# A top-4 router rebuilt from fewer VectorE operations and placed between the steps of a layer norm

## The diff under test

The four largest logits are no longer found by index. `match_replace` overwrites the eight values of a list in the row of logits (four of them are a low constant that stands in four pad columns, the other four are the largest logits), and an unequal comparison with the logits gives the mask. The row numbers plus one are masked and a MAX8 takes the four largest of them, from which one is subtracted; places therefore count from 1. The shares are written once, into the row; the packed copy that is turned for the bias sums is made by ScalarE, twice for the whole kernel (`pack_shares`), instead of by VectorE for each tile. The order of VectorE's list is another: `without_top` and `chosen_mask` stand before `residual2`, and `chosen_rows`, `slots` and `indices` of skew 5 stand between the steps of the residual's statistics.

```diff
@@ -41,6 +41,8 @@
 HIDDEN = NEG * 4.0
 POOL_SETUP = 24
 TABLE_STEPS = 18
+LOWEST, TAKEN = -3.0e38, -2.0e38
+PAD = 8 - K
 KEEP_OK, BV_OK, AL_OK, WVO_OK, VO_OK, TURNED_OK, KT_OK, SETUP_DVE = 2, 4, 5, 6, 8, 13, 14, 15
 RAMP = 4
 BIAS = 2
...
@@ -489,14 +489,15 @@
             pool.tensor_copy(sid[:], sid_i[:]).then_inc(c_pool, 1)
             pool.tensor_copy(x_all[:, :, HOME], home_i[:]).then_inc(c_pool, 1)
             pool.wait_ge(c_pool, 20)
-            pool.tensor_scalar(carry[:], iota16[:], float(CAP), 0.0, ALU.mult, ALU.add).then_inc(c_pool, 1)
+            pool.tensor_scalar(carry[:], iota16[:], float(CAP), 1.0, ALU.mult, ALU.add).then_inc(c_pool, 1)
             pool.memset(zeros[:], 0.0).then_inc(c_pool, 1)
             pool.iota(spare_i[:], [[1, SLOT // P]], base=TOKENS, channel_multiplier=SLOT // P).then_inc(c_pool, 1)
             pool.memset(b2s[:], 0.0).then_inc(c_pool, 1)
-            pool.memset(shares[:], 0.0).then_inc(z_ok, 1)
             pool.wait_ge(c_pool, 24)
             pool.tensor_copy(zeros[:, :, HOME], spare_i[:]).then_inc(z_ok, 1)
             pool.memset(vb[:], 0.0).then_inc(mask_ok, 1)
+            pool.memset(lg[:, :, E:E + PAD], LOWEST).then_inc(low_ok, 1)
+            pool.memset(mx8[:, :, 0:PAD], LOWEST).then_inc(low_ok, 1)
 
             pool.wait_ge(c_dve, KEEP_OK)
             pool.tensor_scalar(hide[:], keep[:], -1.0, -HIDDEN / HALF, ALU.add, ALU.mult).then_inc(mask_ok, 1)
...
@@ -850,9 +851,9 @@
                 mm.then_inc(cot, 1)
 
             def turn_shares(half, bank):
+                pe.wait_ge(sh_in, half + 1)
                 for b in range(B):
-                    a = b * TPB + half * 4
-                    mm = pe.transpose(ps[:, bank, b * P:(b + 1) * P], shares[:, a:a + 4], ident[:])
+                    mm = pe.transpose(ps[:, bank, b * P:(b + 1) * P], shares[:, half, b], ident[:])
                 mm.then_inc(sh_pe, 1)
 
             def bias_sums(half, bank):
...
@@ -873,7 +874,6 @@
                 mm.then_inc(cy, 1)
                 if isinstance(t, int) and t == NT - 1:
                     pe.wait_ge(csub, done(NT - 1))
-                    pe.wait_ge(lst, done(NT // 2 - 1))
                     turn_shares(0, 0)
 
             def turn_x2(t, p, k):
...
@@ -925,7 +925,6 @@
             pe.wait_ge(cqc, done(NT - 1))
             pe.wait_ge(lgb, done(NT - 1))
             pe.wait_ge(x2t, done(NT - 1))
-            pe.wait_ge(lst, done(NT - 1))
             turn_shares(1, 6)
             bias_sums(1, 4)
             pe.wait_ge(tb_dve, TABLE_STEPS)
...
@@ -1088,7 +1087,12 @@
 
             def neg_max(t, p, k):
                 act.wait_ge(l8, done(t))
-                act.activation(lmax[:, p:p + 1], mx8[:, p, 0:1], ACT.Copy, scale=-1.0).then_inc(lmx, 1)
+                act.activation(lmax[:, p:p + 1], mx8[:, p, PAD:PAD + 1], ACT.Copy, scale=-1.0).then_inc(lmx, 1)
+
+            def pack_shares(half):
+                act.wait_ge(lsh, done(half * (NT // 2) + NT // 2 - 1))
+                act.activation(shares[:, half].rearrange("p b (a e) -> p b a e", e=2 * E),
+                               x_all[:].rearrange("p (b a) c -> p b a c", b=B)[:, :, half * 4:half * 4 + 4, D:RW], ACT.Copy).then_inc(sh_in, 1)
 
             def turned_shares(half, bank):
                 act.wait_ge(sh_pe, half + 1)
...
@@ -1358,34 +1365,25 @@
             def logits_out(t, p, k):
                 dve.wait_ge(lg_ps, done(t))
                 dve.wait_ge(lex, freed(t))
-                dve.tensor_tensor(lg[:, p], ps[:, 5, LG:LG + E], rb[:], ALU.add).then_inc(lgb, 1)
+                dve.tensor_tensor(lg[:, p, 0:E], ps[:, 5, LG:LG + E], rb[:], ALU.add).then_inc(lgb, 1)
 
             def largest(t, p, k):
 
                 dve.wait_ge(lgb, done(t))
                 dve.wait_ge(lws, freed(t))
                 dve.sem_inc(passed, 1)
-                dve.max(mx8[:, p], lg[:, p]).then_inc(l8, 1)
-
-            def chosen(t, p, k):
+                dve.max(mx8[:, p, PAD:PAD + 8], lg[:, p, 0:E]).then_inc(l8, 1)
+
+            def without_top(t, p, k):
+
                 dve.wait_ge(l8, done(t))
                 dve.sem_inc(passed, 1)
-                dve.max_index(ix8[:, p], mx8[:, p], lg[:, p]).then_inc(li8, 1)
-
-            def chosen_float(t, p, k):
-                dve.wait_ge(li8, done(t))
-                dve.tensor_copy(ixf[:, p], ix8[:, p, 0:K]).then_inc(lif, 1)
-
-            def one_hot(t, p, k):
-                dve.wait_ge(lif, done(t))
-                dve.tensor_tensor(oh[:, p], iota16[:].unsqueeze(1).broadcast_to([P, K, E]),
-                                  ixf[:, p].unsqueeze(2).broadcast_to([P, K, E]), ALU.is_equal).then_inc(loh, 1)
+                dve.match_replace(rest[:, p], mx8[:, p, 0:8], lg[:, p], TAKEN).then_inc(lrest, 1)
 
             def chosen_mask(t, p, k):
-                dve.wait_ge(loh, done(t))
+                dve.wait_ge(lrest, done(t))
                 dve.wait_ge(pos_ps, freed(t))
-                with nc.allow_low_precision(reason="a sum of zeros and at most a one is exact"):
-                    dve.tensor_reduce(mk[:, p], oh[:, p].rearrange("p r e -> p e r"), AX.X, ALU.add).then_inc(lmk, 1)
+                dve.tensor_tensor(mk[:, p], rest[:, p, 0:E], lg[:, p, 0:E], ALU.not_equal).then_inc(lmk, 1)
 
             def share_sum(t, p, k):
                 dve.wait_ge(lws, done(t))
...
@@ -1394,8 +1392,6 @@
             def all_shares(t, p, k):
                 dve.wait_ge(lwi, done(t))
                 dve.wait_ge(lex, done(t))
-                dve.scalar_tensor_tensor(shares[:, ds(p * TPB + k, 1), 0:E].rearrange("p a e -> p (a e)"), lexp[:, p], winv[:, p:p + 1],
-                                         f(mk[:, p]), ALU.mult, ALU.mult).then_inc(lst, 1)
                 dve.scalar_tensor_tensor(x_all[:, ds(p * TPB + k, 1), D:D + E].rearrange("p a e -> p (a e)"), lexp[:, p], winv[:, p:p + 1],
                                          f(mk[:, p]), ALU.mult, ALU.mult).then_inc(lsh, 1)
...
@@ -1409,23 +1405,25 @@
                 dve.wait_ge(pos_ps, done(t))
                 dve.tensor_tensor(carry[:], ps[:, 6, D + E:D + 2 * E], carry[:], ALU.add).then_inc(lcar, 1)
 
-            def pick_rows(t, p, k):
+            def chosen_rows(t, p, k):
+
                 dve.wait_ge(lpos, done(t))
-                dve.tensor_tensor(ohp[:, p], oh[:, p], pos[:, p].unsqueeze(1).broadcast_to([P, K, E]), ALU.mult).then_inc(lohp, 1)
+                dve.tensor_tensor(posm[:, p], pos[:, p], f(mk[:, p]), ALU.mult).then_inc(lpm, 1)
 
             def slots(t, p, k):
-                dve.wait_ge(lohp, done(t))
-                dve.tensor_reduce(slotf[:, p], ohp[:, p], AX.X, ALU.add).then_inc(lsl, 1)
+                dve.wait_ge(lpm, done(t))
+                dve.sem_inc(passed, 1)
+                dve.max(at8[:, p], posm[:, p]).then_inc(lat, 1)
 
             def indices(t, p, k):
-                dve.wait_ge(lsl, done(t))
-                dve.tensor_copy(idx[:, ds(t, 1), :].rearrange("p a r -> p (a r)"), slotf[:, p]).then_inc(lidx, 1)
+                dve.wait_ge(lat, done(t))
+                dve.tensor_scalar(idx[:, ds(t, 1), :].rearrange("p a r -> p (a r)"), at8[:, p, 0:K], -1.0, None, ALU.add).then_inc(lidx, 1)
 
             dve.wait_ge(ld_b2, 16 * 7)
-            pipeline(dve, NT, [(3, head_inv), (5, rows_of), (3, head_norm), (5, next_rows), (5, pick_rows), (5, slots), (5, indices),
-                               (1, head_max), (4, logits_out), (4, largest), (1, sub_max), (3, residual2), (4, chosen), (3, stats2),
-                               (4, chosen_float), (3, aggr2), (4, one_hot), (3, var2), (4, chosen_mask), (4, share_sum), (4, all_shares),
-                               (3, norm2)])
+            dve.wait_ge(low_ok, 2)
+            pipeline(dve, NT, [(3, head_inv), (3, head_norm), (5, rows_of), (5, next_rows), (1, head_max), (4, logits_out), (4, largest),
+                               (1, sub_max), (4, without_top), (4, chosen_mask), (3, residual2), (5, chosen_rows), (3, stats2), (5, slots),
+                               (3, aggr2), (5, indices), (3, var2), (4, share_sum), (4, all_shares), (3, norm2)])
 
 
             m = [0]
```

More of the change, by code:

```diff
@@ L153, in decoder_layer @@
         idx = sb("idx", [P, NT, K], U32)
-        shares = sb("shares", [P, NT, 2 * E])
+        shares = sb("shares", [P, 2, B, 4 * 2 * E])
         b2s = sb("b2s", [P, D])
@@ L219, in decoder_layer @@
         x2T = sbe("x2T", [P, 2, KD, P])
-        lg = sbe("lg", [P, 2, E])
+        lg = sbe("lg", [P, 2, E + 8 - K])
+        rest = sbe("rest", [P, 2, E + 8 - K])
         lmax = sbe("lmax", [P, 2])
@@ L223, in decoder_layer @@
         top = sbe("top", [P, 2, K])
-        mx8 = sbe("mx8", [P, 2, 8])
-        ix8 = sbe("ix8", [P, 2, 8], U32)
-        ixf = sbe("ixf", [P, 2, K])
+        mx8 = sbe("mx8", [P, 2, 8 - K + 8])
+        at8 = sbe("at8", [P, 2, 8])
         wsum = sbe("wsum", [P, 2])
         winv = sbe("winv", [P, 2])
-        oh = sbe("oh", [P, 2, K, E])
         mk = sbe("mk", [P, 2, E], F32R)
```

(24 more changed lines are left out.)

## The program it belongs to

```python
x = _layernorm(x + _L0_attn_ref(x, ...))
x = _layernorm(x + _L0_xattn_ref(x, ctx_1024, ctx_1024, mask_BxS2_ik0, ...))
x = _layernorm(x + _L0_ffn_ref(x, ...))

def _L0_ffn_ref(hidden_states, router_w, router_b, w1, b1, w2, b2):
    E = 16
    K = 4
    logits = hidden_states @ router_w + router_b
    probs = jax.nn.softmax(logits, axis=-1)
    topw, topi = jax.lax.top_k(probs, K)
    topw = topw / jnp.sum(topw, axis=-1, keepdims=True)
    combine = jnp.sum(jax.nn.one_hot(topi, E, dtype=hidden_states.dtype) * topw[..., None], axis=2)
    ...
    def body(acc, expert):
        w1e, b1e, w2e, b2e, ce = expert
        hmid = jax.nn.gelu(x @ w1e + b1e, approximate=False)
        return (acc + (hmid @ w2e + b2e) * ce[:, None], None)
```

## Baseline

| what | before |
|---|---|
| time, median of 3 (lowest to highest) | 632.03 us (630.23 to 636.09) |
| profiled execution: time, span | 633.45 us, 631.7 us |
| granted TensorE clock over the span | 0.91 of full |
| TensorE matmuls busy | 552.2 us, 87% of the span |
| VectorE busy | 421.9 us, 67%, 973 instructions |
| ScalarE busy | 334.1 us, 53% |
| GpSimd busy | 288.8 us, 46% |
| residual of tile 0 to that of tile 15 (cross-attention stage) | 182.0 to 316.6 us |
| first expert's transposes on TensorE | 340.82 us |

### Profiler output for the unedited kernel

The page is one execution under the profiler, slowest core; times in us unless marked ns, Lnnn a source line. Parts: engine busy times, 40 slices in busy tenths (PEclk is TensorE's granted clock), DMA queues, the critical chain, the costliest instruction groups (busy, mean ns, idle before and its releaser), DMA issues. The chain is left out here.

```text
span 631.7 us, 14566 instructions
## 1 busy us (share of the span) xinstructions
PE 552.2 (87%) x4048; PEld 512.2 (81%) x4048; DVE 421.9 (67%) x973; ACT 334.1 (53%) x650; POOL 288.8 (46%) x264
## 2 busy tenths in 40 slices
PE   6999999999599999999645899999999999999700
PEld 5979988888488787877534899999999999999600
DVE  2646666556568667657462887888888888888326
ACT  2433333333245344344224778777787878787504
POOL 5641111111203554434660146776577776676733
PEclk9999999999999789768655899999999999999955
DMA  8799999700001312213238799999999999998477
GB/s 282 262 385 385 385 386 384 271 0 1 0 2 38 110 56 94 68 40 108 86 129 283 267 253 259 251 260 259 254 267 260 264 258 263 260 244 235 52 185 238
DMA packets 91834, 127.70 MB, mean 202 GB/s; under 512 B 6736, under 2 KB 62992, under 8 KB 91808
## 3 DMA queue, kind: packets, MB, share of 16 engines
q1 hardware_dynamic: 76320, 107.22, 51.1%
q0 software_dynamic: 14592, 19.93, 15.9%
q10 hardware_dynamic: 896, 0.23, 0.2%
HBM read 62.58 MB, written 64.78 MB: 202 GB/s over the span
## 5 line engine op out<-in xcount | busy, mean ns | idle before, releaser
L602 POOL DMA_INDIRECT expert_sum<-yb,home_row x80 | 166.1, 2076 | 106.7 <-DVE home_row L1512 84.5
L345 PE MATMUL ps<-gT_h,w_h 128*128 128x256 f32 x320 | 95.2, 297 | 1.8 <-issue 1.3
L345 PE MATMUL ps<-w_h,h_h 128*128 128x256 f32 x320 | 90.7, 283 | 1.2 <-DVE h_l L1505 1.2
L346 PE MATMUL ps<-gT_l,w_h 128*128 128x256 f32 x320 | 91.7, 287 | 0.0
L347 PE MATMUL ps<-gT_h,w_l 128*128 128x256 f32 x320 | 91.7, 287 | 0.0
L346 PE MATMUL ps<-w_l,h_h 128*128 128x256 f32 x320 | 90.6, 283 | 0.0
L347 PE MATMUL ps<-w_h,h_l 128*128 128x256 f32 x320 | 90.5, 283 | 0.0
L1505 DVE TENSOR_TENSOR h_l<-hf,h_h 128x1024 fp32r<-128x1024 f32 x40 | 49.0, 1226 | 37.7 <-ACT h_h L1156 33.6
L558 POOL DMA_INDIRECT expert_rows<-x_all,idx x64 | 63.5, 992 | 21.6 <-issue 16.9
L1149 ACT ACTIVATE hf<-ps,b1s 128x256 f32<-128x256 f32 x160 | 62.9, 483 | 9.6 <-PE ps L347 9.2
L345 PEld LDWEIGHTS ps<-gT_h,w_h 128*128 128x128 f32 x320 | 62.6, 196 | 2.4 <-issue 1.5
(11 more groups left out here) (238 smaller groups left out, 1347.4 us busy)
## 6 DMA issues: line engine op xcount, KB each, us to landing
expert_rows<-zeros SPq DMA_DIRECT2D x32, 1152.0 KB, 14.4
w1f<-in_L_ffn_w SPq DMA_DIRECT2D x40, 512.0 KB
w2f<-in_L_ffn_w SPq DMA_DIRECT2D x40, 512.0 KB
xg<-expert_rows SPq DMA_DIRECT2D x40, 288.0 KB
total<-expert_sum SPq DMA_DIRECT2D x16, 256.0 KB, 5.9
x_all<-in_x SPq DMA_DIRECT2D x8, 256.0 KB, 7.1
expert_sum<-x_all SPq DMA_DIRECT2D x8, 256.0 KB
expert_sum<-total SPq DMA_DIRECT2D x4, 512.0 KB
```

The costliest lines, as they stand in the source:

```text
L345: pe.matmul(o, ah, bh, start=first, stop=False)
L346: pe.matmul(o, ah, bl, start=False, stop=False)
L602: pool.indirect_dma_start(out=sums[p], out_offset=bass.IndirectOffsetOnAxis(ap=home_row[:, p, c:c + 1], axis=0), in_=yb[:, p, c], in_offse ...
```

## Measured

New time over old: 1.0072, so slower.

| what | before | after |
|---|---|---|
| time, median of 25 runs (lowest to highest) | 632.78 us (625.51 to 637.20) | 638.40 us (629.81 to 646.08) |
| profiled execution: time, span | 633.45 us, 631.7 us | 634.49 us, 632.7 us |
| VectorE busy, instructions | 421.9 us, 973 | 413.6 us, 925 |
| first expert's transposes on TensorE | 340.82 us | 342.84 us |

The changed kernel is slower: the ratio is 1.0072, 95% interval 1.0042 to 1.0102, and the medians differ by 5.6 us. The ratio leaves out runs more than 1.5% above the shortest of their kernel and the medians leave out none, so the two can differ, most of all where a group has one very short run. The profiled execution of the changed kernel is one of its shorter ones, so its span shows less of the loss than the medians do.

A forecast was written before the change was run, and what follows sets the result against it. The prediction took TensorE to set the pace in the cross-attention stage. Its terms, -1.3 - 0.6 + 2.3 + 0.3, summed to about +0.7 us; it forecast 632.6 us, range 628 to 637.

The forecast's parts named there:

- TensorE sets the pace, and nearly all that VectorE saves becomes idle time: Cross-attention stage: TensorE busy 7.96 of 8 us; VectorE's saving, 13 us over 16 tiles, nearly all becomes idle time.
- Shorter list between residual and norm: VectorE's list there hardly shorter; 1 to 1.5 us regained of TensorE's 3.2 us waiting for the normalized tile.
- Two sends in front of the root: Pipeline end, GpSimd: two 1.27 us sends delay tile 15's root to near 320.6, its normalized tile by 2 to 2.5 us.
- for tile 14 a stall covers most: One step before the pipeline's end: the same delay by sends, mostly covered by a stall of all engines.
- Tile 15's own chain 0.6 us shorter: End of the pipeline: tile 15's chain from logits to mask gets about 0.6 us shorter.
- ScalarE's packing up to 1 us: Before the last bias sums: ScalarE's packing adds up to 1 us; 0.3 us in the sum.
- the -1.3 us for the steps: Gain between residual and norm in the cross-attention steps, 1 to 1.5 us, entered in the sum as -1.3 us.
- the +2.3 us for the end: Pipeline end: loss of 2 to 2.5 us from sends ahead of tile 15's root, entered in the sum as +2.3 us.

## Afterwards

### Why the prediction was wrong

The prediction gave 632.6 us, range 628 to 637, and took the change for nearly neutral (its sum, +0.7 us on 632.03, gives 632.7). The changed kernel measured 638.40 us against 632.78 us. The main cause is the order of VectorE's list, not the new operations. The kernel before with nothing but its list reordered as in the change took 638.55 us, against 631.93 us of before in the same group of runs. The new operations in the old order took 631.67 us, against 632.31 us of before (ratio 0.9962, 0.9931 to 0.9993). The order costs time in two places: the mask of the chosen experts now stands ahead of the residual in every step, and the row numbers of a tile now come behind the residual of a later one, so that at the end of the pipeline GpSimd sends rows before it takes the root for which all engines wait.

1. **TensorE sets the pace, and nearly all that VectorE saves becomes idle time.** Right that VectorE's saving is worth little: the new operations are 13 us shorter in sum, as forecast, VectorE's busy time fell by 8.3 us (421.9 to 413.6; neighbouring small operations overlap in the trace), and the new operations in the old order gave 0.6 us by the medians. Wrong was to conclude from the busy times that the steps have slack. TensorE was busy for 7.96 of 8 us, but it is also one link of a ring: head maxima, subtraction, residual, statistics, root on GpSimd, normalized tile on VectorE, its transposes on TensorE, scores of a later tile, head maxima. In the full-clock step before, TensorE went on to the transposes without a wait, and the tile was there only just in time (written from 198.33 to 198.74, transposed from 198.79). With two operations more in the ring TensorE waited 0.30 us for the tile in each such step, although VectorE's busy time in 8 us had fallen from 7.06 to 5.97 us.

2. **Shorter list between residual and norm: 1 to 1.5 us gained.** This is the first step that failed, in its sign. The list between residual and norm was looked at, but not that the replacement and the mask now stand ahead of the residual, right behind the subtraction. They moved the residual back by 0.35 us, and the step at full clock went from 7.12 to 7.39 us. With only these two operations moved behind the variance, where VectorE waits for the root, the step was 7.04 us again and the time 634.75 us. With them left there and the row numbers put back alone it stayed at 7.40 us. VectorE did have idle time in front of the residual in the kernel before (15.0 us over ten residuals, up to 3.1 us each, waiting for TensorE), but in other steps. In the full-clock step the residual followed the subtraction without a gap (195.02, 196.16).

3. **Two sends in front of the root: tile 15 moves by 2 to 2.5 us, and for tile 14 a stall covers most.** The mechanism was right and read from the trace before. Its size was short. The root of tile 15 started 2.96 us behind its variance where it had started 0.09 us behind. The working let the sends start as soon as the row numbers are there, but the first one starts 0.84 us later in either kernel. The larger miss is tile 14, put at almost nothing because the trace before shows a stall there (TensorE, VectorE and ScalarE did nothing from 309.39 to 311.88 but one short operation). The stall isn't tied to that step: it is missing in three of the profiles with the root in time. In the changed kernel TensorE, VectorE and ScalarE all stood still from 308.47 to 311.55 and from 319.04 to 322.26, once for each of the two roots. From the residual of tile 13 to that of tile 15 it took 17.5 us in the mean of the four kernels whose roots were in time and 19.4 us in that of the four profiles whose roots were late, 1.9 us more, besides the 2.9 us of tile 15's own root.

4. **Left out altogether: the end of the sends.** Row numbers that come late leave GpSimd idle in the last steps (3.13, 5.28 and 2.69 us in front of three sends), and its last send starts at 336.49 instead of 330.49. It takes 1.27 us for each send and can't catch up. In one of two profiles of the changed kernel the first expert's load then waited 1.5 us for the landing of the last send (338.04 plus 4.7 us), and so it did in the profile of the order alone; in the other profile of the changed kernel no such wait is seen. The trace of the kernel before had this in sight: ten sends stood in one unbroken row up to 330.49.

5. **Tile 15's own chain 0.6 us shorter, ScalarE's packing up to 1 us.** No run separates the two; together with all else of the new operations they came to a gain of 0.6 us in the old order.

The stages of all eight profiles side by side, from the residual of tile 0 to that of tile 13, on to that of tile 15, and from tile 13's to the first expert's transposes (us):

| kernel | mask ahead of residual | row numbers behind residual | tile 0 to 13 | tile 13 to 15 | tile 13 to experts |
|---|---|---|---|---|---|
| before | no | no | 116.1 | 18.5 | 42.7 |
| new operations, old order | no | no | 115.2 | 17.3 | 41.2 |
| change, row numbers put back | yes | no | 117.5 | 17.5 | 41.5 |
| change, mask behind the variance | no | yes | 115.7 | 19.8 | 46.2 |
| change, root first on GpSimd | yes | yes | 119.3 | 16.8 | 43.2 |
| order alone, old operations | yes | yes | 118.1 | 19.7 | 47.1 |
| the change | yes | yes | 116.0 | 18.9 | 44.4 |
| the change, second profile | yes | yes | 117.2 | 19.2 | 46.4 |

The mean from tile 0 to 13 is 115.7 us with the mask behind the residual (three kernels) and 117.6 us with it ahead (five profiles). The mean from tile 13 to the experts is 41.8 us with the row numbers ahead (three) and 46.0 us with them behind and the sends ahead of the root (four). That is +1.9 and +4.2 us, together 6.1, against 5.6 and 5.7 us in the medians. The times of whole kernels point the same way: with the new operations in the old order 631.67 us, with the mask alone moved ahead 633.73, with the row numbers alone moved behind 634.75, with both 637.62 and 638.40. So the larger part of the loss is the end of the pipeline. In the prediction's own terms, the -1.3 us for the steps was about +1.9, and the +2.3 us for the end about +4.2; these two terms make up the miss. Each row of the table is one execution, the steps before tile 13 scatter by the granted clock (in the changed kernel itself 116.0 and 117.2 us), and neither single part is clear of the kernel before in whole times (ratios 1.0023, 0.9997 to 1.0048, and 1.0011, 0.9981 to 1.0041). The split is therefore rough, while the two mechanisms are shown by the traces of the runs.

The Trainium skill states that each engine has its own instruction stream and that the engines synchronize only through semaphores ("Trainium Architecture — The Big Picture", section "Inside one NeuronCore"). The trace agrees: GpSimd had tile 15's variance at 318.70 and took it at 321.66, behind two sends of another tile that stand ahead of it in its own list.

What stays open: how the 0.27 us of a full-clock step adds up over the sixteen steps. Not all steps differ: one root came 8.07 us behind the last in the kernel before (204.78 to 212.85), and 8.08 us after the change (208.75 to 216.83), as there the residual waits for TensorE's projection in either kernel. How often a kernel runs each kind of step was seen only in single executions. Where the stall of the kernel before (309.39 to 311.88) comes from is open too.

### What to carry to other kernels

Judge a reordering by the chain between two engines' handovers, not by an engine's busy time. In this kernel moving two operations of 0.34 us in sum ahead of the residual lengthened a step by 0.27 us, while VectorE's busy time fell. So an operation that nobody waits for goes behind the one that feeds the next engine, best where that engine's answer is awaited. Look at the last steps of a pipeline by themselves. There an item that moves behind a later tile's work comes late by that tile's wait (tile 13's row numbers were there at 318.57 instead of 313.05), and an engine that waits for it holds back all that stands behind it in its list. If an engine runs in one unbroken row up to the end of a stage, its input must not come later.

### What the runs showed of the hardware

VectorE's match-replace over 128x20 is two instructions in the trace, a load of 83 ns and the replacement of 164 ns; the unequal comparison over 128x16 took 175 ns and the MAX8 over the 128x16 masked row numbers 162 ns. The Trainium skill too has the load and the replacement as two instructions ("VectorE: DVE Perf Modes", section "Two Vector instructions with no wait between them").

The granted clock fell earlier in the kernels in which TensorE had small gaps (0.30 us in each full-clock step of the changed kernel, in front of 192.36 and 199.74). Two stretches of the changed kernel (length of the stretch, busy time of TensorE, its weight loads, VectorE, ScalarE and GpSimd, then the granted clock, the DMA share and GB/s):

```profile
196.00:204.00 8.00, 7.70 (x49) 6.49 (x49) 5.42 (x22) 3.56 (x10) 3.92 (x5) 0.78 0.10 37
204.00:212.00 8.00, 8.00 (x54) 7.05 (x53) 4.67 (x20) 3.95 (x10) 3.37 (x4) 0.80 0.14 55
```

Ahead of these, from 188 to 196 us, TensorE was busy for 7.70 of 8 us at full clock, and its clock then stood at the lower level (1.2 GHz) in part of the next 16 us. In the kernel before it was busy for 7.96 of 8 us from 188 to 196 and from 196 to 204 us and kept the full 2.4 GHz until 212 us. All eight profiles divide in this way: the three with the mask behind the residual kept full clock from 188 to 212 us, and the five with it ahead fell between 192 and 208 us. Over 180 to 300 us the mean was 0.84 to 0.87 in all eight, so only the time of the fall differed, and no gain or loss over the stage can be put down to it.
